# Quarter bias products, a split store of the scores' operands, and a reordered start

### Which function is being tuned?

```python
# x: (32, 256, 128); attention with 16 heads of 8, then a mixture of 8 experts; both with a layer norm behind
q, k, v = split_heads(x @ Wq + bq), split_heads(x @ Wk + bk), split_heads(x @ Wv + bv)
# windows of W = 64 tokens at a stride of 32: 6 of them, and the last 64 tokens (7 per sequence)
scores = einsum('bhnqd,bhnkd->bhnqk', qw, kw) / sqrt(8) + pos_bias[None, :, None]
ow = einsum('bhnqk,bhnkd->bhnqd', softmax(scores), vw)
merged = sum of the windows' outputs by token / number of windows that cover the token
x = layernorm(x + merged @ Wo + bo)
logits = x @ router_w.T                       # 8192 tokens, 8 experts, top 2
g = sigmoid(top2); g = g / (g.sum() + 1e-10)
out = sum over the two experts e of g_e * ((silu(x @ w_gate[e]) * (x @ w_up[e])) @ w_down[e])
x = layernorm(x + out)
```

### What does the change do?

The turned bias was a product of 128 rows with 128 columns of `fold`, high parts in rows 0 to 63 and low parts in rows 64 to 127. Now both bias products are made of quarters of the array (64 rows by 64 columns): four for the high part, and for the turned scores four more for the low part. `bias_hl` is laid out to fit, with the first 512 columns in rows 0 to 63 and the last 512 in rows 64 to 127. The projection of q and k is put ahead of `values` in TensorE's turn 1. Of the four stores of k's halves, two are issued by ScalarE in its unit 3, and SyncE's load of x comes behind the stacks. The weights of the experts are loaded in steps 1, 2 and 3 (counted from 0), one of three DMAs each, instead of ahead of the steps. At the start GpSimd splits q before it clears `v_sb`, VectorE splits k under a semaphore of its own, without waiting for q, and ScalarE issues the first rows of maxima.

```diff
-        bias_hl = sb("bias_hl", [P, 2, 1024], F16)
+        bias_hl = sb("bias_hl", [P, 2, 2, 512], F16)
...
-        halves = sem("halves")
+        halves, first_halves = sem("halves"), sem("first_halves")
...
-        def store_half(eng, k, par, n):
-
-            eng.wait_ge(halves, 4 * k + 2 * n + 2)
+        def scratch_free(eng, k):
+
+            after(eng, s_stacked, 80 * (k - 1))
+            settle(eng)
+            after(eng, t_stacked, 80 * (k - 1))
+            settle(eng)
+
+        def halved(k, n):
+
+            return 4 * k + 2 * n + (0 if k else 2)
+
+        def store_half(eng, k, par, n, copies=range(C)):
+
+            if (k, n) == (0, 1):
+                eng.wait_ge(first_halves, 2)
+            else:
+                eng.wait_ge(halves, halved(k, n))
             eng.nop(nofuse=True)
-            for c in range(C):
+            for c in copies:
...
+        def maxima_in(eng, k):
+
+            after(eng, st_ready, NU * k)
+            settle(eng)
+            eng.wait_ge(maxt_ready, k + 1)
+            settle(eng)
+            for a in range(2):
+                eng.dma_start(max_rows[a:a + 65:64, :, :], maxt_sb[:, 64 * a:64 * a + 64]).then_inc(rows_in, 16)
...
-                    for rows in (0, 64):
-                        sp.dma_start(prob[rows:rows + 64, n, :], src).then_inc(bias_in, 16)
+                    for b in range(2):
+                        sp.dma_start(prob[64 * b:64 * b + 64, n, 0:512],
+                                     src[:, 512 * b:512 * b + 512]).then_inc(bias_in, 16)
...
-                    after(sp, s_stacked, 80 * (k - 1))
-                    settle(sp)
-                    after(sp, t_stacked, 80 * (k - 1))
-                    settle(sp)
-                    for n in range(2):
-                        store_half(sp, k, par, n)
+                    scratch_free(sp, k)
+                    store_half(sp, k, par, 0)
+                    store_half(sp, k, par, 1, range(2))
...
-                def weights():
-
-                    sp.dma_start(wgu_sb[:, :, 1, 0:HID], wg.rearrange("e d h -> d e h")).then_inc(w_in, 16)
-                    sp.dma_start(wgu_sb[:, :, 1, HID:2 * HID], wu.rearrange("e d h -> d e h")).then_inc(w_in, 16)
-                    sp.dma_start(wd_sb[:, :, :, :], wd.rearrange("e (n p) d -> p e n d", p=P)).then_inc(w_in, 16)
-
-                def rows(k):
-
-
-                    after(sp, st_ready, NU * k)
-                    settle(sp)
-                    sp.wait_ge(maxt_ready, k + 1)
-                    settle(sp)
-                    for a in range(2):
-                        sp.dma_start(max_rows[a:a + 65:64, :, :], maxt_sb[:, 64 * a:64 * a + 64]).then_inc(rows_in, 16)
+                def weights(i):
+
+                    if i == 1:
+                        sp.dma_start(wgu_sb[:, :, 1, 0:HID], wg.rearrange("e d h -> d e h")).then_inc(w_in, 16)
+                    if i == 2:
+                        sp.dma_start(wgu_sb[:, :, 1, HID:2 * HID], wu.rearrange("e d h -> d e h")).then_inc(w_in, 16)
+                    if i == 3:
+                        sp.dma_start(wd_sb[:, :, :, :], wd.rearrange("e (n p) d -> p e n d", p=P)).then_inc(w_in, 16)
 
                 def step(i, par, first, last):
                     if there(i + 1):
                         stacks_t(i + 1, 1 - par)
+                    weights(i)
                     if there(i + 2):
                         halves_out(i + 2, par)
-                    if there(i + 3):
-                        load(i + 3, 1 - par)
                     if there(i + 2):
                         landed(i + 2)
                         stacks_s(i + 2, par)
+                    if there(i + 3):
+                        load(i + 3, 1 - par)
                     if there(i + 1):
-                        rows(i + 1)
+                        maxima_in(sp, i + 1)
...
-                sp.wait_ge(rows_cleared, 1)
-                rows(0)
-                weights()
                 all_steps(sp, step)
...
+                split(0, (0,))
                 link(pool.memset(v_sb[:, :, :, :, :, :], 0.0))
                 for a in range(2):
...
                 pool.memset(euler[:, :], EULER).then_inc(v_cleared, 1)
                 pool.wait_ge(v_cleared, 1)
-                split(0, (0,))
                 pool.wait_ge(consts_in, 16 * N_CONST)
...
+                        if (k, n) == (1, 1):
+                            act.wait_ge(first_halves, 2)
+                        elif k:
+                            act.wait_ge(halves, halved(k - 1, n))
...
+                        if u == 3 and there(i + 2):
+                            scratch_free(act, i + 2)
+                            store_half(act, i + 2, par, 1, range(2, C))
...
+                act.wait_ge(rows_cleared, 1)
+                maxima_in(act, 0)
...
-                dve.wait_ge(halves, 2)
                 settle(dve)
-                dve.tensor_copy(qk_hl[:, 1, 0, :], qk_f[:, 1, :]).then_inc(halves, 1)
-                dve.wait_ge(halves, 3)
-                dve.tensor_tensor(qk_hl[:, 1, 1, :], qk_f[:, 1, :], qk_hl[:, 1, 0, :], ALU.subtract).then_inc(halves, 1)
+                dve.tensor_copy(qk_hl[:, 1, 0, :], qk_f[:, 1, :]).then_inc(first_halves, 1)
+                dve.wait_ge(first_halves, 1)
+                dve.tensor_tensor(qk_hl[:, 1, 1, :], qk_f[:, 1, :], qk_hl[:, 1, 0, :],
+                                  ALU.subtract).then_inc(first_halves, 1)
                 dve.wait_ge(bias_in, 64)
-                dve.tensor_copy(bias_hl[:, :, :], prob[:, :, :]).then_inc(dve_made, 1)
+                dve.tensor_copy(bias_hl[:, :, 0, :], prob[:, :, 0:512]).then_inc(dve_made, 1)
                 dve.wait_ge(dve_made, 1)
-                dve.tensor_tensor(bias_hl[64:128, 1, :], prob[64:128, 1, :], bias_hl[64:128, 1, :],
+                dve.tensor_tensor(bias_hl[:, 1, 1, :], prob[:, 1, 0:512], bias_hl[:, 1, 0, :],
                                   ALU.subtract).then_inc(dve_made, 1)
                 clear(1)
...
+                def bias_part(ps, side, part):
+
+                    for n in range(2):
+                        k = slice(64 * n, 64 * n + 64)
+                        for a in range(2):
+                            rows = slice(64 * a, 64 * a + 64)
+                            pe.matmul(ps[rows, n, :], fold[k, rows], bias_hl[k, side, part, :],
+                                      start=(part == 0), stop=False, skip_group_check=True)
+
                 def bias_s(k, v, ps=score_ps, behind=0):
 
                     after(pe, max_done, NU * k + v - behind)
-                    for a in range(2):
-                        for n in range(2):
-                            pe.matmul(ps[64 * a:64 * a + 64, n, :], fold[64 * n:64 * n + 64, 64 * a:64 * a + 64],
-                                      bias_hl[64 * n:64 * n + 64, 0, n * 512:n * 512 + 512],
-                                      start=True, stop=False, skip_group_check=True)
+                    bias_part(ps, 0, 0)
 
                 def bias_t(i, u):
                     after(pe, exp_done, NU * i + u - (0 if there(i + 1) or u == 0 else 1))
-                    for n in range(2):
-                        pe.matmul(turned_scores(i, u)[:, n, :], fold[:, :], bias_hl[:, 1, n * 512:n * 512 + 512],
-                                  start=True, stop=False, skip_group_check=True)
+                    for part in range(2):
+                        bias_part(turned_scores(i, u), 1, part)
...
+                        if u == 1 and there(i + 2):
+                            project_qk(i + 2, par)
                         if 1 <= u <= NU:
                             values(i, par, u - 1)
-                        if u == 1 and there(i + 2):
-                            project_qk(i + 2, par)
                         if u == 2 and there(i + 1):
                             project_v(i + 1, 1 - par, 0)
                         if not first:
```

More of the change, by code:

```diff
@@ L514, in split @@
                         pool.tensor_copy(qk_hl[:, n, 0, :], qk_f[:, n, :]).then_inc(halves, 1)
-                        pool.wait_ge(halves, 4 * k + 2 * n + 1)
+                        pool.wait_ge(halves, halved(k, n) - 1)
                         pool.tensor_tensor(qk_hl[:, n, 1, :], qk_f[:, n, :], qk_hl[:, n, 0, :], ALU.subtract).then_inc(halves, 1)
@@ L533, in table_constants @@
                 def table_constants():
-                    pool.wait_ge(halves, 4 * STEPS)
+                    pool.wait_ge(halves, halved(STEPS - 1, 1))
                     settle(pool)
@@ L677, in qk_copy @@
                         act.wait_ge(qk_ps, 2 * k + n + 1)
-                        after(act, halves, 4 * k - 2 + 2 * n)
+                        if (k, n) == (1, 1):
+                            act.wait_ge(first_halves, 2)
+                        elif k:
+                            act.wait_ge(halves, halved(k - 1, n))
                         act.activation(qk_f[:, n, :], bank[n][:, :], ACT.Identity, bias=b[:, :], scale=s).then_inc(qk_copied, 1)
```

### Where does the old version spend its time?

How to read it: one execution, slowest core, us unless ns; L and a number is a source line. 1 busy time by engine, 2 the same in 40 slices (tenths; PEclk the granted TensorE clock), 3 DMA queues, 4 the chain that set the end, 5 groups by cost and what they waited for, 6 DMA issues and landing times.

```text
span 732.2 us, 33482 instructions
## 1 busy us (share of the span) xinstructions
PE 618.4 (84%) x13466; PEld 491.2 (67%) x13466; DVE 511.8 (70%) x1624; ACT 371.1 (51%) x546; POOL 431.4 (59%) x482
## 2 busy tenths in 40 slices
PE   3688999999998999998998998889999999995000
PEld 1356677666666767666766766689999999995000
DVE  6835787777676886786785776747886667763284
ACT  2143454454443544544543533466777777772076
POOL 7720444654654655655655655657777777777464
PEclk8789999999999999999999999989999999998555
DMA  6894436546437346436346350224345333331493
GB/s 161 240 279 151 133 102 181 150 115 179 138 102 203 98 141 194 140 111 194 109 135 196 96 139 27 64 67 145 102 113 156 114 102 108 107 96 50 171 407 140
DMA packets 83576, 103.54 MB, mean 141 GB/s; under 512 B 15488, under 2 KB 70144, under 8 KB 83424
## 3 DMA queue, kind: packets, MB, share of 16 engines
q1 hardware_dynamic: 71040, 73.87, 35.2%
q0 software_dynamic: 8640, 17.84, 7.6%
q10 hardware_dynamic: 3744, 9.70, 3.5%
HBM read 60.12 MB, written 40.79 MB: 138 GB/s over the span
## 4 chain that ended last, share of the span: by engine, by line
PE 60%; DMA 9%; SPq 8%; issue 7%; DVE 7%; POOL 5%; ACTq 2%; ACT 2%; DVEq 0%; POOLq 0%
SPq L278 5%; PE o_ps L1465 4%; PE o_ps L1341 4%; PE ctx_ps L1465 4%; DMA blocks<-scratch 4%; PE scoret_ps L1301 4%; PE ctx_ps L1355 4%; DMA scratch<-qk_hl 3%; PE score_ps L1294 3%; PE bank L1210 3%; PE o_ps L1335 3%; PE score_ps L1283 3%; SPq L283 3%; PE score_ps L1452 2%; PE score_ps L1454 2%
## 5 line engine op out<-in xcount | busy, mean ns | idle before, releaser
L295 POOL DMA_INDIRECT slots<-rows_sb,slot_at x128 | 128.8, 1007 | 125.9 <-PE o_ps L1341 82.9
L831 DVE TENSOR_REDUCE neg_max<-score_ps 128x16 f32<-128x1024 f32 x109 | 132.8, 1218 | 81.7 <-PE score_ps L1283 78.9
L710 ACT ACTIVATE prob<-scoret_ps 128x1024 f32<-128x1024 f32 x109 | 111.6, 1024 | 118.3 <-PE scoret_ps L1283 116.6
L560 POOL DMA_INDIRECT results<-scaled_sb,result_at x142 | 136.4, 961 | 45.2 <-issue 36.7
L743 ACT CAST w_slot<-wgu_sb 128x1024 fp32r x71 | 74.6, 1051 | 0.2
L1341 PE MATMUL o_ps<-v_sb,prob 128*64 128x18 f32 x2048 | 70.5, 209 | 2.9 <-issue 2.7
L1341 PEld LDWEIGHTS o_ps<-v_sb,prob 128*64 128x64 f32 x2048 | 67.1, 138 | 3.4 <-issue 3.3
L1301 PE MATMUL scoret_ps<-bias_hl,fold 128*128 128x512 f16 x218 | 66.4, 387 | 0.0
L689 ACT COPY v_sb<-bank 64x512 f32<-64x512 f32 (+1 forms) x64 | 36.0, 563 | 55.6 <-PE bank L1271 33.3
L1355 PE MATMUL ctx_ps<-diag,o_sb 128*64 128x64 f32 x896 | 51.4, 235 | 8.4 <-DVE o_sb L846 5.9
L1283 PEld LDWEIGHTS scoret_ps<-blocks,stack 64*64 64x64 f16 x1792 | 39.8, 109 | 22.7 <-issue 3.4
(11 more groups left out here) (186 smaller groups left out, 1498.5 us busy)
## 6 DMA issues: line engine op xcount, KB each, us to landing
stack<-scratch SPq DMA_DIRECT2D x32, 512.0 KB
blocks<-scratch SPq DMA_DIRECT2D x126, 128.0 KB
scratch<-qk_hl SPq DMA_DIRECT2D x120, 128.0 KB
xin<-slots SPq DMA_DIRECT2D x71, 130.0 KB
blocks<-results ACTq DMA_DIRECT2D x16, 512.0 KB, 10.1
x_sb<-in_x SPq DMA_DIRECT2D x16, 256.0 KB
out<-y_sb SPq DMA_DIRECT2D x16, 256.0 KB, 2.8
results<-scaled_sb,result_at POOLq DMA_INDIRECT x142, 2.2
```

The lines of the kernel that those rows point to most:

```text
L295: nc.gpsimd.indirect_dma_start(slots, bass.IndirectOffsetOnAxis(ap=slot_at[:, k % 2, n:n + 1], axis=0), rows_sb[:, k % 2, n // TT, n % TT, ...
L560: pool.indirect_dma_start(results, bass.IndirectOffsetOnAxis(ap=result_at[s % RBUF][:, t:t + 1], axis=0), scaled_sb[:, s % RBUF, t, :], No ...
L710: act.activation(prob[:, (par + u) % 2, :], turned_scores(i, u)[:, :, :].rearrange("p b c -> p (b c)"), ACT.Exp).then_inc(exp_done, 1)
L831: dve.tensor_reduce(neg_max[:, par, :, v, :], ps[:, :, :].rearrange("p b (h k) -> p b h k", k=W), AX_X, ALU.max, negate=True).then_inc(max ...
```

### How long did it take before?

| what | value |
|---|---|
| time, median of 3 runs | 738.95 us (732.08 to 739.29) |
| the profiled execution | 733.95 us, span 732.2 us |
| mean granted TensorE clock | 0.935 |
| TensorE (PE) busy | 618.4 us, 84% |
| VectorE / ScalarE / GpSimd busy | 511.8 / 371.1 / 431.4 us |
| PE in the chain that ended last | 60% |
| PE busy, 290 to 326 us (a stretch of the steps) | 34.5 of 36.0 us |
| PE busy, 0 to 38.7 us (up to the first step) | 18.2 of 38.7 us |
| PE busy, 420 to 690 us (the end of the steps and the experts) | 240.1 of 270 us |
| bytes moved by DMA | 103.54 MB, mean 141 GB/s |

### What did the forecast say?

The prediction took TensorE, busy in over nine tenths of the steps and executing in order, as the bound. Gains of 7, 5 and 3.5 us summed to 15.5 us, for a forecast of 723 us, range 710 to 733.

### Faster or slower?

The edit cost 1.1% of the run time.

The change made the kernel slower. It takes 741.31 us, the median of 42 runs (734.34 to 751.66), against 733.49 us for the kernel before in as many runs beside it (724.86 to 745.44). The ratio is 1.0113, with a 95% interval of 1.0092 to 1.0134; every ratio in this text leaves out the runs that are over 1.5% above the fastest of their kernel. Much of the spread goes with the granted clock of TensorE, the share of full speed that the chip allowed it: over the runs of the changed kernel its mean lies between 0.921 and 0.951, and 0.01 more of it goes with 5.5 us less.

The account below looks back on a forecast made before the run.

Parts of the forecast that it names:

- the quarter bias products: Bias products in TensorE's steps: turned bias at twice 0.22 us, 0.12 us switch saved in four turns, about 7 us gained.
- read-back of q and k: Store and read-back of q and k in the steps: sooner projection and fewer SyncE stores end TensorE's waits, 5 us gained.
- the start: Before the steps: maxima's rows issued 1.5 us sooner by ScalarE, q and k split 2 us sooner, 3.5 us gained.
- given back: Across the kernel: 1 or 2 us of the 15.5 us gain expected to be lost to other waits.
- The experts' part: The experts' part of the kernel: claimed to stay as it was, no gain or loss counted.
- The other side: Steps: ScalarE's issues delay exponentials, weights collide with stores; TensorE waits over 1 us more per step, about 748 us; slower: 0.03.

Follow-up runs that it names:

- the change without either: The changed kernel with values back ahead of the projection of q and k and the bias products of before; 0.9960 of the kernel before.

### Why was the prediction wrong?

The prediction was 723 us (710 to 733), from a gain of 15.5 us: 7 by the quarter bias products, 5 by an earlier read-back of q and k, 3.5 at the start. It expected 1 or 2 us to be given back, but 723 is 738.95 less the whole 15.5. The kernel became 1.13% slower, 741.31 us against 733.49 beside it. The main cause is two parts of the change, of like size, that stand on TensorE's path: the projection of q and k ahead of `values`, and the bias products by quarters. With the projection put back behind `values` the changed kernel takes 1.0011 of the time before, with the bias products put back 1.0041, with both put back 0.9960, where the change as it is takes 1.0113. In single executions at full clock, eleven steps (2 to 13) take 314.15 us with both in, 310.11 without the projection ahead and 310.23 without the quarters: 4 us for each, or 0.36 us a step. A third part is the start, where the first product of step 0 that needs the maxima comes 2.5 us later; with the first rows of maxima issued by SyncE again the changed kernel takes 1.0019, and the intervals of these ratios overlap, so that the order of the three by size is not settled.

As an estimate from these numbers, 4 and 4 us lost in the steps and 2.5 at the start, less the 5.4 us of waits for `blocks` that went, make 5 us; the medians differ by 7.8. The rest is not placed.

**The projection ahead of values.** The prediction counted only what the sooner projection brings the DMA chain, and put all other waits at 1 or 2 us. That is the step that failed: the traces above put the cost of the order at 4 us, and TensorE's wait for `neg_max`, VectorE's maximum, rose by 6.3. `values` of unit 0 now stands behind the projection, which takes 1.91 us. VectorE works through its program in order as well, and there the reciprocal of unit 0 (which needs `values`) and the norm of the step before stand between one maximum and the next; all are held up with it. The bias product waits for the maximum, because it writes the bank that the maximum reads. TensorE's wait for maxima went from 1.2 to 7.5 us in the eleven steps. The same order put alone into the kernel before raised it there to 7.7, 0.8 us in nearly every step; and where only the norm was moved away from ahead of the maximum, the bias product's wait vanished (and a larger one, for the context, came up, at 1.031 of the time before, a part of which goes with a lower granted clock). Even with `values` ahead the norm can hold the maximum up: once, when it had waited 2.8 us for a transfer that reads its rows, TensorE waited 3.7 us for the maximum.

The norm also became longer. In the changed kernel its instructions have a median of 630 ns, and 343 with `values` put back ahead; in the kernel before they have 346, and 631 with the projection put ahead there. The timeline of the changed kernel shows what runs beside it, GpSimd's split of q and k, which starts as soon as they are projected:

```profile
330.23 1.16 POOL L528 TENSOR_TENSOR qk_hl<-qk_f,qk_hl 128x512 f16<-128x512 f32 x1
...
330.76 2.75 DVE L893 TENSOR_SCALAR rows_sb<-res,mean_var,rstd 128x128 f32<-128x128 f32 x4
...
331.33 0.61 POOL L526 CAST qk_hl<-qk_f 128x512 f16<-128x512 f32 x1
...
332.02 1.16 POOL L528 TENSOR_TENSOR qk_hl<-qk_f,qk_hl 128x512 f16<-128x512 f32 x1
```

Four instructions of some 0.34 us take 2.75. The Trainium skill says in "SBUF — State Buffer", section "Who interferes with whom", that the port pair that VectorE and GpSimd share is the only one with contention, and that it is an exclusive lock. The traces agree that the two engines get in each other's way: the same instruction has a median of 630 ns where the split runs beside it, and of 343 ns where it mostly does not. That it is a lock, no run here shows.

**The quarter bias products.** The prediction expected eight quarters to take twice 0.22 us, with the switch of 0.12 us between shapes of product saved in the four turns of a step in which it saw no full 128x128 product ahead of the bias, 7 us in all. Two things in that step failed. The eight quarters bring a switch of their own: at full clock they take 0.56 us wherever they stand, behind a full product as behind one of 128 rows by 64 or by 32 columns. And a full product stands ahead of the turned bias in five of the seven places, not in three: in turn 4 these are the transposes behind the norm, and at the end of a step, where the next one's first turned bias is made, a product with `member`. In turns 1 to 4 nothing is gained (0.56 + 0.22 us against 0.43 + 0.34). At the end of a step nothing is either: the bias is 0.11 us longer (0.56 against 0.45), and the context product behind it as much shorter. Only turns 5 and 6, behind the router's product and behind `values`, gain 0.10 us each (0.56 + 0.22 against 0.54 + 0.34). These are rows of turn 5 before and in the changed kernel; the times of neighbouring groups overlap, and from the end of the first to the end of the last it is 0.87 and 0.78 us:

```profile
253.08 0.44 PE L1229 MATMUL bank<-rw_sb,x1t_sb 128*32 128x8 f32 x32
253.45 0.60 PE L1301 MATMUL scoret_ps<-bias_hl,fold 128*128 128x512 f16 x2
253.98 0.41 PE L1294 MATMUL score_ps<-bias_hl,fold 64*64 64x512 f16 x4
```

```profile
255.81 0.44 PE L1249 MATMUL bank<-rw_sb,x1t_sb 128*32 128x8 f32 x32
256.18 0.63 PE L1315 MATMUL scoret_ps<-bias_hl,fold 64*64 64x512 f16 x8
256.64 0.39 PE L1315 MATMUL score_ps<-bias_hl,fold 64*64 64x512 f16 x4
```

That makes 0.2 us a step, an estimate of 3 us in all instead of 7. The Trainium skill says in "TensorEngine Tiling (Array Packing)", section "Key Properties", that a change of the tiling mode, not of the tile alone, drains TensorE. The traces agree: a change between these shapes costs 0.10 to 0.12 us.

And even those 3 us are not seen. With the quarters in, TensorE has 672 more products, and in the stretch of eleven steps it stands idle without a releaser for 9.7 to 14.2 us in four kernels with quarters (9.7 in the change, 11.7, 12.4 and 14.2), and for 4.8 to 9.2 in five without (7.2 before, 4.8, 6.7, 7.0, and 9.2 with eight full products; 6.7 and 12.4 are from executions with a dipped clock). The quarters alone made the kernel before 1.0133 times as long (1.0051 to 1.0215). A kernel with as many products, the turned bias in eight full ones of 128 columns, took 1.0043 (1.0002 to 1.0084). So a part of the cost may come with the number of instructions and a part with their form; the runs don't settle the shares, nor what the idle pieces wait for. The Trainium skill says in "Advanced Engine Details and Errata", section "ISA Cache", that instructions come in lines of 16 KB, 256 at a time. The profile's queue for instructions has 114 packets with 1.87 MB in the changed kernel and 108 with 1.77 MB before, which is 16 KB each; no run here ties the idle pieces to them.

**The read-back of q and k.** The prediction counted 5 us for the end of the waits for `blocks`. They went from 5.4 us to none. This step came out as forecast, but the 5.4 us were handed to the wait for the maximum. The projection ahead, alone in the kernel before, left none of it; the change with `values` put back ahead left 0.5 us, and with the bias products put back too 2.6. The 5.4 us are not a fixed price, however: with nothing but the turned bias cut into eight full products, the kernel before waited 1.4 us for `blocks`.

**The start.** The prediction counted 3.5 us, for rows of maxima issued sooner by ScalarE and for q and k split sooner. The maxima came only 0.5 us sooner (their copy at 32.88 us, not 33.41). VectorE's clearing of `blocks`, 6.88 us, stands ahead of them and began 1.1 us sooner; and from 24 to 33 us the granted clock of TensorE was 0.54, near the lower of its two levels (1.2 and 2.4 GHz), where it was 1.00 before (in the 4 us ahead of that TensorE was busy for 1.4 us, and for all 4 before the change), so that the four bias products between two maxima took 0.64 us instead of 0.41. The rows were issued 2 us sooner and landed 2.5 us later: their 28 KB took 6.73 us, while SyncE, no longer held by them, issued 1 MB of turned stacks beside them. In three more kernels with this start they took 7.5 to 7.9 us, and in three more with the start of before 2.6 to 3.3. With the rows issued by SyncE ahead of those stacks the first turned product starts at 37.90 us instead of 41.26. Whether it is the stacks or ScalarE's queue that the rows suffered from was not parted. This term missed by 6 us, and its sign was wrong.

**The experts' part** was to stay. Behind the eleven steps the changed kernel takes 323.44 us and the kernel before 325.76.

**The other side** was named as exponentials held up by ScalarE's new issues, and weights that collide with the stores. TensorE's waits in the eleven steps show no wait for exponentials and none for a DMA. The way to a slower kernel was another, which the prediction did not have; its chance of 0.03 for slower was far too small.

### What carries over to other kernels?

When work is moved ahead of other work on an engine that is busy nine tenths of the time, follow what now stands behind it through the programs of the other engines: a consumer of the delayed result may execute in order in front of something that the first engine waits for. Count a switch of TensorE's tile shape at both ends of a run of products, look up in the trace what stands ahead of each run, and count the instructions too, before small products are put in the place of large ones. When a small DMA that the next stage waits for goes to another queue, look at what large transfers its old place had kept back. And when a change has several parts, measure each beside the whole: here the gain of one part was smaller than what the others lost.

### What had not been expected of the hardware

On one chip two kernels with the projection ahead of `values` had a higher mean granted clock than the kernel before: 0.943 over 10 runs with that order alone and 0.939 over 10 runs of the change with the first rows by SyncE, against 0.933 over 25 runs before. Two without it did not: 0.933 over 10 runs of the change with `values` ahead, 0.932 over 4 of the quarters alone. Over 44 runs of the changed kernel, 0.01 of mean clock goes with 5.5 us. So differences of the clock between kernels enter the ratios, and there they would hide a part of what that order costs. It is no rule that a kernel in which TensorE waits more gets more clock: with the norm behind the next maximum it waited most, and on its chip the mean clock was 0.919 over 4 runs, against 0.933 over 7 before. On a third chip the difference was small (0.942 for the change with full bias products, 0.938 before, but 0.940 for the change without either). What sets it was not isolated.

Runs of TensorE's products over the same rows and columns differ by their cut: behind a full product the turned bias takes 0.43 us as two full products of 512 columns, 0.45 as eight full products of 128, and 0.56 as eight quarters of 512. The first two take 0.54 and 0.55 us behind the router's product, whose tiles are 128 rows by 32 columns, so a change to and from that shape costs as well.
